# Cross-attention rows: LayerNorm by tokens, four of eight sine units beside the loop, and a new order between rows

### Which function is being tuned?

```python
def box_relational_embedding(boxes):
    ...
    delta_x = jnp.log(jnp.clip(jnp.abs((cx - jnp.swapaxes(cx, 1, 2)) / w), 0.001, None))
    delta_y = jnp.log(jnp.clip(jnp.abs((cy - jnp.swapaxes(cy, 1, 2)) / h), 0.001, None))
    delta_w = jnp.log(w / jnp.swapaxes(w, 1, 2))
    delta_h = jnp.log(h / jnp.swapaxes(h, 1, 2))
    ...
    return jnp.concatenate([jnp.sin(mul), jnp.cos(mul)], axis=-1)
g = jax.nn.relu(jnp.einsum('bnmd,hd->bhnm', emb, Wg) + bg[None, :, None, None])
a = jnp.einsum('bhqd,bhkd->bhqk', q, k) / jnp.sqrt(jnp.float32(D_K))
mn = jax.nn.softmax(jnp.log(jnp.clip(g, 1e-06, None)) + a, axis=-1)
out = jnp.einsum('bhqk,bhkd->bqhd', mn, v)
```

### Which lines change?

The LayerNorm of the next row is made with tokens on partitions: x is loaded by tokens, its statistics and a root by three Newton steps run on DVE in tiles 12 to 25 of the loop, and the normalised rows are transposed on TensorE after the last tile. Units 4 to 7 (blocks 2 and 3) are made in tiles 5 to 20 of their own row's loop, with their 16-bit halves split by DVE (high) and GpSimd (low); units 0 to 3 stay between the loops, ahead of the queries on ACT. The preparation starts at tile 31 instead of 33. The raw inputs of the next row are loaded after the loads of units 4 to 7. The order of stores and loads between loops is new, and the diagonal copies of the first group move from DVE to GpSimd. Removed lines of the four order functions between loops are left out (the old functions are printed above), and so are removed bodies and further small changes of waits.

```diff
-            UNITS = [(0, 0), (0, 1), (3, 0), (3, 1), (1, 0), (1, 1), (2, 0), (2, 1)]
+            UNITS = [(0, 0), (0, 1), (1, 0), (1, 1), (2, 0), (2, 1), (3, 0), (3, 1)]
+            EARLY, UNIT_AT, UNIT_STEP = 4, 5, 4
+            LOWS = (2, 3, 5, 6, 8, 10, 12, 14)
...
+            def home(m):
+                return m % 2 if m < EARLY else 1
+            def cosine(m):
+                return cosines[m % 2] if m < EARLY else pairs_of[m % 2]
+            def lows(n, m):
+                return LOWS[7] * n + LOWS[m]
...
+            def tokens_sp(n):
+                if n:
+                    sp.wait_ge(s["xT"], C * n)
+                sp.dma_start(xin[:, :, :], o("x")[n].rearrange("(q p) d -> p q d", p=P)).then_inc(s["xin_in"], 16)
...
             def raw_sp(n):
                 if n:
                     for m in (6, 7):
                         sp.wait_ge(*stored(m, n - 1))
-                    sp.wait_ge(s["xlo"], n)
...
+            def beside_sp(n):
+                if n + 1 < B:
+                    tokens_sp(n + 1)
+                for m in range(EARLY, 8):
+                    unit_sp(n, m)
+                for m in range(EARLY, 8):
+                    load_sp(n, m)
+                if n + 1 < B:
+                    raw_sp(n + 1)
+                if n:
+                    sp.wait_ge(s["x1_out"], 16 * n)
+                sp.dma_start(xres[:, :, :], o("x")[n].rearrange("(q p) d -> p q d", p=P)).then_inc(s["xres_in"], 16)
...
             def prepare_pool(n, t):
-                if t == 14 and n < B:
+                if t == FIRST - 2 and n < B:
                     pool.wait_ge(s["raw_in"], 144 * (n + 1))
...
+            def tokens_dve(n, t):
+                if n == B:
+                    return
+                var, rstd, half = (lnroot[:, i, :] for i in range(3))
+                bits = rstd.bitcast(I32)
+                root = Chain(s["ln_root"])
+                root.n = 12 * n + 3 * max(t - 18, 0)
+                if t in (12, 14):
+                    dve.wait_ge(s["xin_in"], 16 * (n + 1))
+                    for q in (t - 12, t - 11):
+                        dve.bn_stats(lnstat[:, q, :], xin[:, q, :]).then_inc(s["ln_stat"])
+                if t == 16:
+                    for q in range(QB):
+                        dve.wait_ge(s["ln_stat"], QB * n + q + 1)
+                        dve.bn_aggr(lnmv[:, q, :], lnstat[:, q, :]).then_inc(s["ln_aggr"])
+                if t == 18:
+                    dve.wait_ge(s["ln_aggr"], QB * (n + 1))
+                    root.after(dve.tensor_scalar(var, lnmv[:, :, 1], EPS, None, ALU.add))
+                    dve.wait_ge(s["ln_root"], root.n)
+                    root.after(dve.tensor_scalar(bits, var.bitcast(I32), 1, None, ALU.logical_shift_right))
+                    dve.wait_ge(s["ln_root"], root.n)
+                    root.after(dve.tensor_scalar(bits, bits, -1.0, ROOT_BITS, ALU.mult, ALU.add))
+                if t in (19, 20, 21):
+                    dve.wait_ge(s["ln_root"], root.n)
+                    root.after(dve.scalar_tensor_tensor(half, var, -0.5, rstd, ALU.mult, ALU.mult))
+                    dve.wait_ge(s["ln_root"], root.n)
+                    root.after(dve.tensor_tensor(half, half, rstd, ALU.mult))
+                    dve.wait_ge(s["ln_root"], root.n)
+                    root.after(dve.scalar_tensor_tensor(rstd, half, 1.5, rstd, ALU.add, ALU.mult))
+                if t in (24, 25):
+                    dve.wait_ge(s["ln_root"], 12 * (n + 1))
+                    for q in (2 * t - 48, 2 * t - 47):
+                        dve.tensor_scalar(xin[:, q, :], xin[:, q, :], lnmv[:, q, 0:1], rstd[:, q:q + 1], ALU.subtract,
+                                          ALU.mult).then_inc(s["ln"])
+            def tokens_pe(n, c):
+                if c == 0:
...
-                pe.wait_ge(s["sq"], C * (n + 1))
-                matmul(bank[4][:, :], [(ones_mean[:, :], lnsq[:, c, :]) for c in range(C)]).then_inc(s["var"])
+                    pe.wait_ge(s["exp"], TILES * n - 1 + c)
+                for q in range(QB):
+                    last = pe.transpose(bank[c][:, q * P:(q + 1) * P], xin[:, q, c * P:(c + 1) * P], ident[:, :])
+                last.then_inc(s["xT"])
+            def tokens_act(n, c):
+                act.wait_ge(s["xT"], C * n + c + 1)
+                if n and c == 0:
+                    act.wait_ge(s["pv"], VG * n - 1)
+                act.activation(xhl[:, 0, c, :], bank[c][:, :], ACT.Copy).then_inc(s["xhi"])
+            def tokens_low_dve(n, c):
+                dve.wait_ge(s["xhi"], C * n + c + 1)
+                dve.tensor_tensor(xhl[:, 1, c, :], bank[c][:, :], xhl[:, 0, c, :], ALU.subtract).then_inc(s["xlo"])
...
+            def waves_act(n):
+                act.wait_ge(s["sep_r"], n + 1)
+                act.activation(waves, waves, ACT.Sin, scale=TURN).then_inc(s["sep_sin"])
...
-            def unit_act(n, m):
+            def fold_act(n, m):
                 act.wait_ge(s["r"], 8 * n + 2 * (m // 2) + 2)
                 if m == 0 and n:
                     act.wait_ge(s["pv"], VG * n)
-                if m >= 2 and m % 2 == 0:
-                    act.wait_ge(s["lo"], 12 * n + split_done(m - 2))
-                if m >= 2 and m % 2:
-                    act.wait_ge(s["lo_odd"], 4 * n + m // 2)
-                act.activation(cosine[m % 2], turns(m), ACT.Abs).then_inc(s["fold"])
+                if m == 2:
+                    act.wait_ge(s["lo"], lows(n, 0))
+                if m == 3:
+                    act.wait_ge(s["lo_odd"], 2 * n + 1)
+                if m == 4:
+                    act.wait_ge(*stored(2, n))
+                if m >= 6:
+                    act.wait_ge(s["lo"], lows(n, m - 2))
+                act.activation(cosine(m), turns(m), ACT.Abs).then_inc(s["fold"])
+            def wave_act(n, m):
                 act.wait_ge(s["fold"], 8 * n + m + 1)
                 act.activation(turns(m), turns(m), ACT.Sin, scale=TURN).then_inc(s["sin"])
-                act.activation(cosine[m % 2], cosine[m % 2], ACT.Sin, scale=-TURN, bias=col("quarter")).then_inc(s["cos"])
...
+                act.activation(cosine(m), cosine(m), ACT.Sin, scale=-TURN, bias=col("quarter")).then_inc(s["cos"])
+            def unit_act(n, m):
+                fold_act(n, m)
+                wave_act(n, m)
+            def beside_act(n, t):
+                m, step = EARLY + (t - UNIT_AT) // UNIT_STEP, (t - UNIT_AT) % UNIT_STEP
+                if t >= UNIT_AT and m < 8 and step < 2:
+                    (fold_act, wave_act)[step](n, m)
+            def between_act(n):
+                if n == 0:
+                    for c in range(C):
+                        tokens_act(0, c)
+                    waves_act(0)
+                    for i in range(3):
+                        key_act(0, i)
+                unit_act(n, 0)
+                for i in (3, 4):
                     key_act(n, i)
+                unit_act(n, 1)
+                for i in (5, 6, 7):
+                    key_act(n, i)
+                for m in (2, 3):
                     unit_act(n, m)
...
-            def high_dve(n, m):
+            def high_dve(n, m, parts=(0, 1)):
                 if m == 0:
                     dve.wait_ge(s["r"], 8 * n + 8)
                 if m == 1:
                     dve.wait_ge(s["sep_a"], n + 1)
-                if m >= 2:
-                    dve.wait_ge(*stored(m - 2, n))
-                for src, at, name in ((turns(m), 0, "sin"), (cosine[m % 2], 2, "cos")):
+                if m >= 2 and 0 in parts:
+                    dve.wait_ge(*stored(m - 2 if m < EARLY else m - 1, n))
+                for i in parts:
+                    src, name = ((turns(m), "sin"), (cosine(m), "cos"))[i]
                     dve.wait_ge(s[name], 8 * n + m + 1)
...
+                for i, src in enumerate((turns(m), cosine(m))):
+                    if i == 1 and m in (1, 3):
+                        break
+                    pool.wait_ge(s["hi"], 16 * n + 2 * m + i + 1)
+                    pool.tensor_tensor(stage[:, home(m), 2 * i:2 * i + 2, 1, :], src, stage[:, home(m), 2 * i:2 * i + 2, 0, :],
...
+            def beside_dve(n, t):
+                m, step = EARLY + (t - UNIT_AT - 2) // UNIT_STEP, (t - UNIT_AT - 2) % UNIT_STEP
+                if t >= UNIT_AT + 2 and m < 8 and step < 2:
+                    high_dve(n, m, (step,))
+            def beside_pool(n, t):
+                m, step = EARLY + (t - UNIT_AT - 2) // UNIT_STEP, (t - UNIT_AT - 2) % UNIT_STEP
+                if t >= UNIT_AT + 2 and m < 8 and step == 0:
+                    low_pool(n, m)
+            def between_dve(n):
+                if n == 0:
+                    for c in range(C):
+                        tokens_low_dve(0, c)
+                    separable_dve(0)
+                    for i in range(3):
+                        key_dve(0, i)
+                high_dve(n, 0)
+                for i in (3, 4):
                     key_dve(n, i)
```

(149 more changed lines are left out.)

176 lines of the change are left out of this document (30 added, 146 removed).

### Where does the old version spend its time?

The page is one execution under the profiler, slowest core; times in us unless marked ns, Lnnn a source line. Parts: engine busy times, 40 slices in busy tenths (PEclk is TensorE's granted clock), DMA queues, the critical chain, the costliest instruction groups (busy, mean ns, idle before and its releaser), DMA issues. The chain is left out here.

```text
span 3262.1 us, 60015 instructions
## 1 busy us (share of the span) xinstructions
PE 2673.8 (82%) x23772; PEld 1552.4 (48%) x23772; DVE 2321.6 (71%) x5731; ACT 1461.4 (45%) x2396; POOL 821.2 (25%) x551
## 2 busy tenths in 40 slices
PE   1289979979879878997997987997998675998886
PEld 0144535535435444553553543554666562555554
DVE  3687777777778778787777877874675525578776
ACT  1545645654664664664565565442333011222221
POOL 1442242242243234234224224111000302111100
PEclk7699989989989999998998998998897897999898
DMA  2180081063045027008107204405000553012100
GB/s 89 43 214 4 7 234 28 2 189 78 2 129 138 2 65 201 2 20 221 28 2 200 66 2 137 98 2 200 28 27 20 196 166 99 26 39 71 39 7 20
DMA packets 152181, 256.00 MB, mean 78 GB/s; under 512 B 26687, under 2 KB 94936, under 8 KB 143320
## 3 DMA queue, kind: packets, MB, share of 16 engines
q1 hardware_dynamic: 148830, 243.77, 26.6%
q0 software_dynamic: 3072, 8.39, 0.8%
HBM read 156.34 MB, written 95.79 MB: 77 GB/s over the span
## 5 line engine op out<-in xcount | busy, mean ns | idle before, releaser
L825 ACT ACTIVATE eb<-bank,small 128x512 f32<-128x512 f32 x512 | 352.1, 688 | 668.1 <-DVE junk L874 667.7
L874 DVE TENSOR_SCALAR_CACHE_REDUCE junk<-bank 128x512 f16<-128x512 f32 x512 | 350.2, 684 | 209.9 <-PE bank L754 203.9
L754 PE MATMUL bank<-kT,qbd 128*32 128x512 f16 x6144 | 431.5, 387 | 3.6 <-ACT eb L825 3.6
L772 PE MATMUL bank<-feat,kron 128*128 128x512 f16 x1536 | 424.4, 386 | 0.0
L883 DVE SCALAR_TENSOR_TENSOR pb<-bank,eb 128x512 f32<-128x512 f32 x512 | 350.5, 685 | 44.6 <-issue 44.6
L784 PE MATMUL bank<-ident,pb 128*128 128x128 f32 x2048 | 314.7, 277 | 18.7 <-DVE pb L888 10.8
L888 DVE TENSOR_SCALAR pb<-pb,small 128x512 f32<-128x512 f32 x512 | 311.9, 609 | 18.0
L784 PEld LDWEIGHTS bank<-ident,pb 128*128 128x128 f32 x2048 | 254.5, 142 | 138.1 <-DVE pb L888 41.1
L837 ACT ACTIVATE ptT<-bank 128x512 f32<-128x512 f32 x512 | 304.3, 594 | 11.8 <-PE bank L784 11.6
L794 PE MATMUL bank<-ptT,vv 128*64 128x64 f32 x8192 | 266.9, 224 | 50.5 <-ACT ptT L837 50.5
L424 POOL TENSOR_SCALAR qbd<-qhl,cols 128x512 f16<-128x512 f16 x224 | 170.5, 781 | 482.9 <-PE bank L754 482.9
(11 more groups left out here) (289 smaller groups left out, 4505.3 us busy)
## 6 DMA issues: line engine op xcount, KB each, us to landing
feat_scratch<-stage SPq DMA_DIRECT2D x64, 1024.0 KB, 5.8
feat<-feat_scratch SPq DMA_DIRECT2D x64, 1024.0 KB, 11.1
stage<-in_boxT SPq DMA_DIRECT2D x32, 256.0 KB, 11.0
w1e<-in_w1T SPq DMA_DIRECT2D x8, 1024.0 KB, 6.2
w2e<-in_w SPq DMA_DIRECT2D x8, 1024.0 KB, 9.6
stage<-in_ctxT SPq DMA_DIRECT2D x8, 512.0 KB, 10.6
stage<-in_boxT SPq DMA_DIRECT2D x32, 128.0 KB, 12.3
xin<-in_xT SPq DMA_DIRECT2D x8, 512.0 KB, 14.5
```

The lines of the kernel that those rows point to most:

```text
L754: last = pe.matmul(Sb[t % 2][32 * i:32 * i + 32, :], qbd[:, g, x, i, j, :], kT[:, y, 4 * g + i, :], start=(x == y), stop=(x == 1))
L772: last = pe.matmul(G, kron[:, x, HT * g:HT * (g + 1), :].rearrange("p h i -> p (h i)"), feat[:, q % SLOTS, j, y, :], start=False, stop=(x ...
L825: act.activation(eb[:, t % 2, :], Sb[t % 2][:, :], ACT.Exp, bias=small[:, t % 2, 3:4], scale=LOWER).then_inc(s["exp"])
L874: dve.tensor_scalar(junk[:, t % 2, :], Sb[t % 2][:, :], -LOWER, None, ALU.mult, ALU.min, accum_out=small[:, t % 2, 3:4]).then_inc(s["top"])
```

### How long did it take before?

| | |
|---|---|
| time, median of 3 runs | 3268.89 us (3268.32 to 3275.53) |
| profiled execution, own time | 3264.18 us |
| profiled execution, span | 3262.1 us |
| TensorE matmul busy | 2673.8 us (82%) |
| TensorE weight load busy | 1552.4 us (48%) |
| DVE busy | 2321.6 us (71%) |
| ACT busy | 1461.4 us (45%) |
| GpSimd busy | 821.2 us (25%) |
| mean granted TensorE clock | 0.913 |

### What was predicted before the run?

TensorE was taken as the limit in the loop, with waits and a lower clock between loops. 20 us gained less 8 and 3 us lost: net 9 us a row, about 75 us in all, giving 3195 us, range 3125 to 3270.

### Faster or slower?

Change in run time: -4.1%.

The kernel with the change takes 3137.11 us (median of 4 runs, 3133.95 to 3144.03), the kernel before 3271.26 us beside it. The ratio is 0.9592, 95% interval 0.9571 to 0.9613: 134 us faster. The profiled execution has a span of 3136.5 us (before 3262.1).

A forecast was written before the change was run, and what follows sets the result against it.

The forecast's parts named there:

- TensorE waits between loops: Between loops TensorE waits 15.3 us for query halves and 4.8 us before first gains, with its clock falling to 0.67.
- 20 us a row from between the loops: Between loops, most of TensorE's 20 us of waits and some of the clock come back: 20 us less a row.
- 8 us a row for units beside the loop: In the loop, ACT is full and units share one stage buffer: 2 us lost a unit, 8 us a row.
- the burst: In the loop, a unit's 5 us of ACT work within one tile delays an exponential.
- 3 us for late inputs: The next row's raw inputs load behind four unit loads and may reach the preparation late: 3 us more a row.
- The rival sum: Full ACT and late inputs stall the loop 25 us a row, five more than gained: 3305 us; chance of slower 0.13.

### Why was the prediction right, and which of its terms were not?

Below, the gap is the time from the last exponential of a row to the first of the next, and the loop the time from the first to the last exponential of a row.

**Outcome and main cause.** The prediction was 3195 us with a range of 3125 to 3270; the kernel took 3137 us against 3271 us. Direction and range hold, and the gain of 134 us is nearly twice the 75 us forecast. The largest part is the new order's early start between rows: the sines of the separable waves right behind the last tile, and the first units ahead of the remaining keys. Added to the kernel before that had only the new LayerNorm, it took the time from 3262 to 3184 us, 78 us. The LayerNorm alone gave 8 us (3270 to 3262). The remainder of the order, with the preparation two tiles earlier, gave 18 us (3184 to 3166; the loop fell from 184.7 to 182.0 us). Four units beside the loop gave the last 29 us (3166 to 3137). These steps add up in this sequence; another sequence may share them out otherwise, and 22.6 of the last 29 us lie ahead of the first row.

**Partly luck: the largest cause has no term in the sum.** The sum names the four units and the LayerNorm chain as what shortens the gap. These two gave 37 us of time together. The order between rows gave 96 us, and the prediction does not speak of it. The 20 us taken for the gap were near what the named changes gave (22.1 us for the units, 3.0 for the LayerNorm), while the costs in the loop were put too low; the missing term more than made up for that.

**TensorE waits between loops: the right place.** It was said that TensorE idles there for queries that stand among the sine units, at a clock of 0.67. Its wait for halves of the queries fell from 130.2 to 8.4 us ahead of the queries' matmuls, and from 40.7 us to nothing among those ahead of the first gains, which is 20 us a row. After the change it is busy for 10.00 of 10 us there at 1.00, and the queries' matmuls take 387 ns instead of 490. With all eight units still between the loops the first of these waits was 47.6 us (early start alone) and 82.7 us (the whole new order).

**20 us a row from between the loops: mis-sized, it was 34.7 us.** Of these, 22.1 us are the units, 3.0 the LayerNorm, 10.5 the early start, and the rest of the order took 0.9 back. Three things were not in the sum. First, the listed waits of TensorE leave out the first tiles. Before, the first score matmuls ran at 1231.25 us and the first exponential at 1247.66 us, since DVE still had casts of units 6 and 7 and the last queries to do ahead of the first maximum. After, it is 1151.19 and 1152.81 us, 15 us less. Second, the path: not the queries by themselves set the end, but a chain from the store of the separable rows through the stage buffers to the last unit's casts. With eight units that chain takes about as long in every order (54 to 55 us before, 55 to 57 with the early start, 56 to 58 with the whole new order), so the gap moves with its beginning (26.7 us behind the last exponential before, 23.7 with the LayerNorm alone, 11.6 with the early start) and with its length (35 us with four units: 1117.86 to 1152.81). Third, about 4 us a row are not saved but only stand elsewhere: two projections of the values, 2.75 us each, now run in the first two tiles of the loop.

**8 us a row for units beside the loop: right in kind, nearer 6 us.** The last row's loop, which has no preparation and no LayerNorm beside it, grew from 167.6 to 178.2 us. Of these 10.6 us, 5.9 fall in tiles 5 to 21, where the units run, and 4.2 in tiles 0 to 4, which are mostly the moved projections. The tiles show the burst as forecast: four tiles, each with two Sin passes and two table loads, take 5.9 us; at the same places three had taken 4.2 us and one 3.7.

**3 us for late inputs: mis-sized, some 8 to 10 us.** The mechanism was named rightly. The next row's inputs landed at 1006.96 us, after four unit loads, while ACT's first pass for the next row was due at about 1003 us; GpSimd then had 5.6 us of casts, splits and sums to make first. The tile took 11.90 us instead of 2.27 us. With the inputs loaded ahead of the last two units it took 2.16 us, the mean loop fell by 8.0 us, and the kernel took 3080 us: this term alone ate 57 us, three tenths of the 191 us that the change would else have given.

**No term for DVE.** What the added casts on DVE cost is within the 5.9 us above. But the small steps of the LayerNorm's root cost more than their size: a 128x4 product took 2.13 us in two tiles of each row, and these tiles together 4.3 us more than without it. With the root moved three tiles on, the kernel took 3128 us, 10 us less, since the wait for late inputs took up most of what was won. The earlier preparation worked the other way: tiles 31 to 62 took 99.5 us before and 96.1 us once the inputs came in time. That was not in the sum either, and it was not tried by itself.

**What would have turned it.** The rival sum had the loop stalled by 25 us a row, more than the gap gives. The loop did grow, by 19.1 us; the gap gave 34.7 us. With the 20 us forecast for the gap, the seven rows together would have given 6 us.

### What carries over to other kernels?

- Follow the chain between two loops from its first store to the first instruction of the next loop, on every engine, and see when it begins; listed waits of the busiest engine count only part of what moving its beginning brings. Here a chain of some 55 us stayed about as long as it was, and 78 us of time came from starting it 12 us earlier in every row.
- Work that moves beside a loop also moves the loads behind it in the same queue. Ask what reads them next: issuing the next row's inputs ahead of the loads of two units was worth 57 us, twice the 29 us measured for moving the units.
- Judge a moved part by gap and loop apart: for the four units, 22.1 us won and 19.8 us lost a row nearly cancel in the total, and hide a wait that can be removed. Then look tile by tile whether work has only crossed the border between the two, as 4 us a row did here.

### What did the runs show of the hardware?

- **A small DVE product is held for a whole GpSimd instruction.** The 128x4 product took 2.13 us (from 964.28) while GpSimd's 2.13 us subtraction ran (from 964.27), and so did two of the three products in each of seven rows; the others took 0.16 us. With the root moved its mean fell from 1306 to 249 ns. The Trainium skill, "SBUF — State Buffer", section "SBUF: two separate sides", says that DVE and GpSimd share a port pair by an exclusive lock, which the one that starts first holds for its whole instruction; among others this holds for a DVE operation with two SBUF inputs beside a GpSimd operation that reads SBUF. The trace agrees: the hold is as long as the GpSimd instruction and not a share of it. The scalar_tensor_tensor step just ahead, at 964.10, took 0.15 us and had ended before GpSimd began.
- **Behind a load in small pieces the queue was held.** Behind the 512 KB load of the separable rows, the next transfers took 11.96 or 11.24 us (three small loads) or 8.41 us (one store of 1 MB) to issue; most other issues there took 0.3 to 0.8 us. During the hold data moved at only 52 to 61 GB/s in the kernel before (1203.5 to 1211 us). Taking the three loads out of the way brought 0.7 us of gap. That the small pieces are the reason is read from this order of events; no run changed them.
- **TensorE's clock.** Between the loops of the kernel before TensorE was busy for 3.94 and then 2.91 of 10 us in two windows in a row, with 0.80 and 0.67 of full speed granted as the means of these windows (its levels are 1.2 and 2.4 GHz). Windows of 2 us between rows 3 and 4 show a fall (columns: PE, PEld, DVE, ACT and POOL busy, clock, DMA share, GB/s):

```profile
1202.00:1204.00 2.00, 0.00 (x0) 0.00 (x0) 0.90 (x2) 1.97 (x4) 0.12 (x1) 1.00 0.21 45
1204.00:1206.00 2.00, 0.00 (x0) 0.00 (x0) 2.00 (x4) 2.00 (x3) 2.00 (x1) 0.60 0.33 50
1206.00:1208.00 2.00, 1.57 (x4) 0.59 (x5) 1.03 (x2) 0.84 (x2) 2.00 (x2) 0.50 0.33 57
1208.00:1210.00 2.00, 2.00 (x6) 0.76 (x5) 0.00 (x0) 1.41 (x2) 0.46 (x1) 0.50 0.32 56
```

  TensorE stood still, the clock fell to the lower level, and when matmuls came again they ran at it. In the kernel after, busy for 10.00 of 10 us at the place of the first two windows, it is granted 1.00. The matmuls of queries and values there take 48 us less in all, some 6 us a row; how much of the gain that is by itself was not measured.
- **Not explained.** What follows the attention (the same code in all kernels) took 1053 us in the kernel before and 1055 to 1063 us in the others.
